# Four waits moved in a gated depool and feed-forward kernel

### Which function is being tuned?

```python
x = x + tanh(g_xattn) * (rmsnorm(layernorm(x), g_res) @ W_in.T + b_in + depool[plug])
x = x + tanh(g_ffn) * (layernorm(x) @ W.T + b + (layernorm(x) @ V_r) @ C.T)
# depool: scan s[t] = a * s[t-1] + u[t] over rmsnorm(context); plug: which scan row each row takes
```

### Which lines change?

In VectorE's loop, `make_pick` stands ahead of `residual` in odd iterations, `low2` stands behind `residual` in iteration 15, and the second group of `own_rows` is made at the end of iteration 5 instead of iteration 4. In TensorE's loop, the wait for the split of the second weights stands behind `gather` in iteration 2, the wait for the flag stands there in iteration 3, and iteration 5 no longer waits for the second `own_rows`, which iteration 7 waits for in `spread`.

```diff
@@ VectorE @@
             for i in range(1, H + 2):
                 b = i // 2
-                if 1 < i <= H:
+                if 1 < i <= H and i != H - 1:
                     low2(i - 1)
                 if i + 4 < H:
                     sums1(i + 4)
+                if i % 2 == 1 and b + 1 < B:
+                    make_pick(b + 1)
                 if i < H:
                     residual(i)
+                if i == H - 1:
+                    low2(i - 1)
                 if i <= H:
                     recip2(i - 1)
...
                 if i % 2 == 1 and b + 1 < B:
-                    make_pick(b + 1)
                     dp_low(b + 1)
...
-                if i == 4:
+                if i == 5:
                     V.tensor_copy(inrow_ps[:, LO:], inrow[:, 1]).then_inc(s["inrow_up"], 1)
                     dve.wait_ge(s["inrow_up"], 1)
                     own_part(1, inrow_ps[:, LO:])
@@ TensorE @@
-                if i == 2:
-                    pe.wait_ge(s["w2_split"], 1)
-                    pe.wait_ge(s["flag_set"], 1)
                 if 1 < i <= H:
                     transpose2(i - 1)
                 if i % 2 == 1 and b + 1 < B:
                     decay(b + 1)
-                    if i == 5:
-                        wait(pe, "expanded", 2)
                     spread(b + 1)
...
                 if i < H:
                     gather(i)
+                if i == 2:
+                    pe.wait_ge(s["w2_split"], 1)
+                if i == 3:
+                    pe.wait_ge(s["flag_set"], 1)
                 if i > 1 and i != H:
                     ffn(i - 2, by_tile=i == H + 1)
```

### Where does the old version spend its time?

How to read it: one execution, slowest core, us unless ns; L and a number is a source line. 1 busy time by engine, 2 the same in 40 slices (tenths; PEclk the granted TensorE clock), 3 DMA queues, 4 the chain that set the end, 5 groups by cost and what they waited for, 6 DMA issues and landing times.

```text
span 91.8 us, 1865 instructions
## 1 busy us (share of the span) xinstructions
PE 81.4 (89%) x602; PEld 71.2 (78%) x602; DVE 76.5 (83%) x180; ACT 51.4 (56%) x132; POOL 63.8 (70%) x61
## 2 busy tenths in 40 slices
PE   4799999999599999589999999999999999699910
PEld 1183878678498998379979997999799989598800
DVE  1269999999799699967998999799979976999920
ACT  0599929865996648613956395639553343332100
POOL 6302945699999988894598959887999582854000
PEclk9999999999999999999999999999999999999999
DMA  1899999999995940391033012302030311033341
GB/s 19 317 390 354 403 406 403 404 416 402 387 408 178 360 161 0 30 396 38 0 114 114 4 47 74 114 0 111 7 117 4 114 58 56 0 121 114 117 176 60
DMA packets 6827, 16.05 MB, mean 175 GB/s; under 512 B 896, under 2 KB 1408, under 8 KB 6816
## 3 DMA queue, kind: packets, MB, share of 16 engines
q1 hardware_dynamic: 6384, 15.44, 45.1%
q10 hardware_dynamic: 432, 0.47, 1.9%
HBM read 11.71 MB, written 4.19 MB: 173 GB/s over the span
## 4 chain that ended last, share of the span: by engine, by line
DVE 40%; PE 34%; issue 10%; POOL 6%; DMA 3%; DVEq 1%; ACT 1%; ACTq 0%
PE a_ps L746 12%; DVE x_sb L433 8%; DVE out_sb L457 6%; PE b_ps L799 6%; DVE bn L411 5%; DVE pick L480 5%; PE t_ps L774 4%; PE g_ps L786 4%; DMA lens<-in_mask 3%; DVE x1t_lo L437 3%; PE dp_ps L809 3%; DVE dp_lo L472 2%; POOL t_sb L691 2%; PE plug_ps L821 2%; PE plug_ps L822 1%
## 5 line engine op out<-in xcount | busy, mean ns | idle before, releaser
L686 POOL TENSOR_TENSOR xt_lo<-in_sb,xt_hi 128x512 fp32r<-128x512 f32 x16 | 20.5, 1284 | 12.4 <-ACT xt_hi L305 6.8
L681 POOL TENSOR_TENSOR out_sb<-x_sb,second_sb 128x512 f32<-128x512 f32 x16 | 20.6, 1286 | 7.1 <-DVE x_sb L433 7.1
L328 ACT CAST x1t_hi<-t_ps 128x512 fp32r<-128x512 f32 x16 | 9.4, 588 | 19.3 <-PE t_ps L774 19.3
L691 POOL TENSOR_TENSOR t_sb<-t_sb,in_sb 128x512 f32<-128x512 f32 x15 | 19.3, 1286 | 0.7 <-ACT t_sb L314 0.7
L746 PE MATMUL a_ps<-w_hi,xt_hi 128*128 128x256 f32 x60 | 18.6, 310 | 0.0
L799 PE MATMUL b_ps<-w_hi,x1t_hi 128*128 128x256 f32 x62 | 17.4, 281 | 0.1
L799 PE MATMUL b_ps<-w_lo,x1t_hi 128*128 128x256 f32 x62 | 17.2, 277 | 0.0
L799 PE MATMUL b_ps<-w_hi,x1t_lo 128*128 128x256 f32 x62 | 17.2, 277 | 0.0
L746 PE MATMUL a_ps<-w_hi,xt_lo 128*128 128x256 f32 x60 | 16.8, 279 | 0.0
L746 PE MATMUL a_ps<-w_lo,xt_hi 128*128 128x256 f32 x60 | 16.7, 279 | 0.0
L433 DVE TENSOR_TENSOR x_sb<-g_ps,t_sb 128x512 f32<-128x512 f32 x16 | 10.9, 684 | 6.1 <-PE g_ps L786 6.1
(11 more groups left out here) (119 smaller groups left out, 164.6 us busy)
## 6 DMA issues: line engine op xcount, KB each, us to landing
in_sb<-in_x SPq DMA_DIRECT2D x16, 512.0 KB, 8.9
out_x<-out_sb SPq DMA_DIRECT2D x15, 256.0 KB, 2.1
ctx_sb<-in_ctx SPq DMA_DIRECT2D x8, 256.0 KB, 7.3
second_sb<-in_second SPq DMA_DIRECT2D x1, 384.0 KB, 6.5
first_sb<-in_first ACTq DMA_DIRECT2D x1, 258.0 KB, 3.5
gb_sb<-in_gain_bias SPq DMA_DIRECT2D x1, 256.0 KB, 5.3
out_x<-out_sb SPq DMA_DIRECT2D x2, 128.0 KB, 2.9
con<-in_consts ACTq DMA_DIRECT2D x1, 131.0 KB, 4.8
```

Of the source, the lines that this page charges most:

```text
L328: A.copy(x1t_hi[:, i % 2], t2_ps[:]).then_inc(s["hi2"], 1)
L681: G.tensor_tensor(out_sb[:, i], x1_sb[:, i % 3], b2_b.unsqueeze(1).to_broadcast([P, 2, D]), ALU.add).then_inc(s["x1b_done"], 1)
L686: G.tensor_tensor(xt_lo[:, i % XR], xt_sb[:, i], xt_hi[:, i % XR].bitcast(F32), ALU.subtract).then_inc(s["xt_lo_done"], 1)
L691: G.tensor_tensor(t_sb[:, i % TR], t_sb[:, i % TR], x_sb[:, i], ALU.add).then_inc(s["tx_done"], 1)
```

### What were the times without the change?

| what | value |
|---|---|
| time, median of 3 runs | 93.59 us (93.09 to 95.16) |
| profiled execution | 94.02 us, span 91.8 us |
| PE busy | 81.4 us (89%) |
| DVE (VectorE) busy | 76.5 us (83%) |
| ACT (ScalarE) busy | 51.4 us (56%) |
| POOL (GpSimd) busy | 63.8 us (70%) |
| granted TensorE clock | full from the first slice to the last |
| chain that ended last | DVE 40%, PE 34%, issue 10%, POOL 6%, DMA 3% |

### What happened to the run time?

Faster: a run takes 3.6% less time than it did.

The changed kernel took 89.91 us, the median of ten runs (89.61 to 90.88), and the kernel before 93.54 us in the same comparison (92.78 to 95.16): a ratio of 0.9636, with a 95% interval of 0.9596 to 0.9675, so 3.6% faster. The profiled executions took 90.42 us (span 88.3 us) and 94.02 us, both about 0.5 us above their medians, so their difference, 3.60 us, can be read from the two traces.

A forecast was written before the change was run, and what follows sets the result against it. TensorE was taken to set the pace, with VectorE following closely. Terms 1.4 + 0.15 + 1.0 + 0.7 = 3.25 us, less 0.2 us, took 93.6 us to about 90.6 us, with 8 chances in 10 for 89.8 to 91.7 us.

The forecast's parts named there:

- the two parts of a late x1: TensorE's transposes: each late x1 costs a 0.12 us gap plus 0.22 us of refilling (0.66 against 0.44 us).
- what TensorE waited for in the last pair: Last pair of halves: TensorE waits 0.7 us for the selection, and the earlier selection removes that wait.
- the use of taking the last x1 early: End of the kernel: x1 of half 15 ahead of the low part keeps the tail from giving much gain back.
- the moved selection matrix: VectorE, odd halves: about 0.65 us of selection fits the 0.65 us idle for the gather; all behind it moves up.
- The size of a late x1: Even halves: x1 becomes punctual before three of the four pairs, 3 x 0.34 = 1.0 us.
- The wait for own_rows: TensorE before its spread: the 1.4 us wait goes; 0.8 us of moved VectorE work keeps x1 of half 6 late.
- The wait for the second weights: TensorE, early: held 1.0 us, but x1 of half 1 is ready only at 24.13 us, so about 0.15 us returns.
- The tail: Last pair to the end: 0.7 us from the selection wait, less 0.2 us for a late last low part.
- a late low part: End of the kernel: 0.2 us deducted for a last low part that VectorE still finishes late.
- The rival: VectorE cannot keep up, x1 stays late in each pair: only 1.3 us return, 92.3 us; within 2% had chance 0.11.

### Why was the prediction right?

The forecast of 90.6 us, with a range of 89.8 to 91.7 us, held the measured 89.91 us. It was right in direction and in its main mechanism, and 0.7 us short in size. Some of its steps did not hold: the two parts of a late x1, what each move is worth alone, what TensorE waited for in the last pair, and the use of taking the last x1 early.

**The main cause is the moved selection matrix.** In odd halves VectorE stood idle for 0.63 us and more, waiting for TensorE's gather, while the selection for the next batch, whose input was ready, stood behind x1 in its program. Put ahead of x1 it ran in that gap, and everything behind it on VectorE moved up by as much: from the start of x1 of half 7 to that of half 8 it was 55.05 - 50.65 = 4.40 us and is 52.27 - 48.51 = 3.76 us. Where x1 of the even halves used to come after TensorE was ready for it, it is now there in time. With this move alone the kernel took 90.96 us, a ratio of 0.9764 to the kernel before (0.9733 to 0.9794), and the trace was 2.63 us shorter from iteration 3 to the end, of 3.25 us for the whole change. VectorE's busy time stayed the same (76.5 us before, 76.7 us with this move), so the gain is the order and no saved work. An early selection is not enough by itself: with it early and one more VectorE pass of 0.6 us in its old place, the ratio went from 0.9636 to 0.9855. VectorE was then busy for 18.00 of 18.00 us, so this run shows that VectorE's time is what counts, and not at which place.

**The size of a late x1.** The prediction put it at 0.34 us per pair of halves (a gap of 0.12 us and 0.22 us of refilling), three times. Measured between the same TensorE instruction of successive pairs it was 8.77 - 8.34 = 0.43 us, 8.77 - 8.37 = 0.40 us, and 10.29 - 8.33 - 1.53 = 0.43 us in the pair with the own_rows wait: 1.26 us, not 1.0 us. Both parts were off, in opposite directions. The transposes that the prediction read as 0.44 us in the stream last 0.60 us there, against 0.66 us behind a gap: the 0.44 us come from the chain of waits, where a piece is cut at the end of the piece before it. By starts in the timeline of iteration 9, the transposes came 0.41 us behind the last matmul ahead and now come 0.12 us behind it, a gap of 0.29 us and not 0.12 us; from them to the counts it is 1.11 us behind a gap and 0.99 us in the stream, 0.12 us and not 0.22 us. That their sum of 0.34 us came near 0.41 us is in part luck. Two starts in the timeline are the safer ruler.

**The wait for own_rows.** The prediction took 1.4 us from the list of waits and said that the moved 0.8 us of VectorE work would keep x1 of half 6 late. The delay was 1.53 us: from the transposes to the counts of the next batch it is 39.37 - 36.73 = 2.64 us where it is 48.13 - 47.02 = 1.11 us in the next pair. The list shows 1.38 us, since it counts idle time only from the recorded end of the matmul ahead (37.99 us), whose record still runs when the next one starts in an unbroken stream (0.47 us long, with 0.31 us from start to start). The Trainium skill ("Perfetto Trace Analysis", section "Tensor Engine Instruction (MATMUL, LD_WEIGHTS)") says that the profiler computes a matmul's end and doesn't observe it; the trace agrees as far as the 1.38 us and the 1.53 us differ. Half 6 did stay late, a little more than before (8.89 us against 8.76 us), so that 1.53 - 0.13 = 1.40 us were left, as forecast. But this share is not what the move is worth. Moved alone, own_rows gave 0.5 us (ratio 0.9949, 0.9922 to 0.9976; 0.78 us in the trace), and with own_rows alone put back to its old place in the changed kernel 0.5 us were lost (ratio 0.9689 against 0.9636, intervals that overlap; 0.61 us in the trace), never 1.4 us. The selection moved alone gave 2.2 us (2.63 us in the trace), where the prediction gave it 1.0 + 0.7 = 1.7 us: it also shortens the wait for own_rows by 0.65 us and makes x1 of half 6 punctual. The sum of the terms held for the two moves together, and their division between the moves did not.

**The wait for the second weights.** It was put at 0.15 us of its 1.0 us, because x1 is ready only just before the weights. That held nearly: with this wait put back in the changed kernel the time was 90.03 us (ratio 0.9612 against 0.9636), no difference that the runs resolve, and in the trace the transposes behind it came 0.2 us later, or 0.37 us counted from a scan matmul ahead of them. Of the 0.29 us that the trace won ahead of iteration 3, 0.12 us is an earlier start of the whole stream (a matmul of the scan, the same in both, stands at 20.28 and at 20.16 us) and no effect of the change.

**The tail.** The prediction gave 0.7 us for the last selection less 0.2 us for a late low part, 0.5 us; from the counts of iteration 13 to the last VectorE instruction the trace shows 13.46 - 12.87 = 0.59 us. The sum was about right, but two reasons were wrong. First, TensorE did not wait for the selection there. With the added VectorE pass the last selection was there over 3 us before TensorE's gather, and the gather still waited 0.71 us and started 0.11 us behind the end of the scan's low part, as in the kernel before (0.10 us). The gain came because this low part stands behind the selection on VectorE and moved up with it: the gather starts 79.08 - 77.74 = 1.34 us behind the transposes before the change and 75.48 - 74.79 = 0.69 us behind them after it. Second, x1 of half 15 ahead of the low part of half 14 doesn't protect the tail. With the old order put back the time was 90.11 us (ratio 0.9674, 0.9643 to 0.9704, against 0.9596 to 0.9675), and the tail 12.82 us instead of 12.87 us. The transposes behind the two need both, since this low part reads the PSUM bank that they write, so the order of the two doesn't matter to them.

**The whole in the trace.** From the start of the span to the last VectorE instruction the changed kernel is 87.50 - 83.96 = 3.54 us shorter, where the terms summed to 3.05 us. Of the 0.49 us between them about 0.26 us is the late x1, 0.12 us the earlier start, 0.09 us the tail, and the rest the second weights.

**The rival** was a VectorE that can't keep up with TensorE, at 92.3 us. It didn't happen: in the pair of 8.37 us from iteration 9 on, VectorE stood idle for 0.22 us, so it had about 8.1 us of work. It did with the added pass: with 0.6 us more VectorE was never idle and the pair took 8.67 us. The changed kernel is thus only 0.2 us per pair away from being paced by VectorE. The same stretch of the kernel before and of the changed one, busy us of each engine:

```profile
44.00:62.00 18.00, 17.74 (x145) 16.67 (x144) 16.74 (x39) 11.51 (x33) 15.11 (x12) 1.00 0.16 60
```

```profile
44.00:62.00 18.00, 17.72 (x147) 16.87 (x146) 17.78 (x41) 11.58 (x32) 15.84 (x14) 1.00 0.16 60
```

The columns are the stretch and its length, PE, PEld, DVE, ACT and POOL busy, the granted clock, the share of DMA and GB/s; the kernel before stands first. VectorE went from 16.74 to 17.78 us of 18 us. TensorE's busy time didn't change (17.74 and 17.72 us), so it would have shown none of the gain: its matmuls overlap in the records.

### What carries over to other kernels?

When an engine waits at one instruction for another engine, look behind that instruction in its own program for work whose inputs are ready; as long as it fits into the idle time (here 0.65 us of work where 0.63 us were idle) it costs almost nothing ahead of the wait, and everything behind it moves up. Price a wait by what would end last without it, since the engine that has to do the moved work may have no room: here 1.4 us were worth 0.5 to 0.8 us, and 1.0 us were worth 0.2 to 0.4 us of the trace and nothing that the runs resolve. Where an instruction waits for two others, the releaser that the profile names may be the wrong one: compare its end with the start of the instruction that waited. And where a third instruction waits for both of two neighbours, their order gave nothing here.

### What was not expected of the hardware?

The end of the kernel isn't a constant. Between the start of the last VectorE instruction and the end of the span lay 88.3 - 83.96 = 4.3 us in the changed kernel, but 89.4 - 86.02 = 3.4 us in the one with the added VectorE pass, with the same two last stores of 128 KB. The page's row for these stores (count, KB, median us from issue to landing), first of the changed kernel, then of the other:

```profile
out_x<-out_sb SPq DMA_DIRECT2D x2, 128.0 KB, 2.9
```

```profile
out_x<-out_sb SPq DMA_DIRECT2D x2, 128.0 KB, 2.1
```

And the time in which the queue issued them, from the timelines of the two:

```profile
84.36 1.93 SPq L252 DMA_DIRECT2D out_x<-out_sb  x2
```

```profile
86.47 0.81 SPq L253 DMA_DIRECT2D out_x<-out_sb  x2
```

The stores landed 0.8 us sooner where their issue took 0.81 us instead of 1.93 us. The issue alone doesn't account for it: in the changed kernel with only the wait for the second weights put back, the issue took 0.81 us as well, yet the stores took 2.5 us to land and 88.2 - 84.15 = 4.05 us passed to the end. The Trainium skill ("DMA: Bandwidth & Descriptors", section "Anatomy of one DMA — SWDGE (gpsimd) path") gives about 2.0 us as the fixed cost of a transfer on that path, most of it the receipt of the last write; the stores here, on another path, took 2.1 to 2.9 us from issue to landing. What lengthens the issue or the landing wasn't tried and stays open. Over the eight traces the time from the last VectorE instruction to the end lay between 3.4 and 4.4 us. That is more than the whole effect of moving own_rows, so single spans should not be compared below about 1 us: where the compute ended differs by 2.06 us between these two kernels, and the spans by 1.1 us.
